# Projection of attention in a new order, squares and rotation by pairs of tiles, one block with attention

### Which function is being tuned?

```python
c_q = _rms(x @ W_DQ, q_ln_w)                  # 64 latent columns
q_nope, q_rope = c_q @ W_UQ, c_q @ W_QR       # 8 heads, 32 + 32 columns each
c_kv = _rms(x @ W_DKV, kv_ln_w)               # 128 latent columns
k_nope, v = c_kv @ W_UK, c_kv @ W_UV          # 2 key/value heads
k_rope = x @ W_KR
q_rope, k_rope = _apply_rope(q_rope, cos, sin), _apply_rope(k_rope, cos, sin)
q, k = _rms(concat(q_nope, q_rope), q_head_norm_w), _rms(concat(k_nope, k_rope), k_head_norm_w)
scores = einsum('bhqd,bhkd->bhqk', q, k) * HD ** (-0.5)
attn_out = einsum(softmax(causal(scores)), v) + x @ W_VR
h = h + attn_out @ W_O
```

### Which lines change?

Squares move from GpSimd to ScalarE, two tiles in one instruction; rotation and the sum of squares take two tiles of a quad in one instruction (tiles 0 and 2, then 1 and 3); the residual becomes a step of its own. GpSimd only gathers, all 32 tiles at once. The order of the steps in each engine's program is new, and three quads of statistics and two of normalization come ahead of the loop. `front` and `attend` share one block: GpSimd starts attention when the rms of the first quad is there, TensorE's scores wait for the last residual, and the sums, root and reciprocal of the last quad's heads are done within attention's steps 0 and 1. Buffers of attention that are written early are allocated outside of both.

```diff
+        def square(act, n):
+            if in_range(n, TILES):
+                act.wait_ge(roped, n + 2)
+                after(act, head_sums, n - 2)
+                act.activation(sq[:, n % 4:n % 4 + 2], qk[:, both(n)], ACT.Square).then_inc(squared, 2)
+        def sum_up(dve, n):
+            if in_range(n, TILES):
+                dve.wait_ge(squared, n + 2)
+                dve.tensor_reduce(hs[:, n // QUAD % 2, both_in_quad(n), :], sq[:, n % 4:n % 4 + 2], AX.X, ALU.add
+                                  ).then_inc(head_sums, 2)
...
-            def square(n):
-                pool.wait_ge(roped, n + 1)
-                after(pool, head_sums, n - 3)
-                pool.tensor_tensor(sq[:, n % 4], qk[:, tile_of(n)], qk[:, tile_of(n)], ALU.mult).then_inc(squared, 1)
-            for q in range(3):
-                gather(q)
-            for q in range(QUADS):
-                gather(q + 3)
-                for n in range(q * QUAD, (q + 1) * QUAD):
-                    square(n)
+            for t in range(TILES):
+                pool.indirect_dma_start(h[:, t, :], None, mixed_rows,
+                                        bass.IndirectOffsetOnAxis(ap=source[:, t:t + 1], axis=0)
+                                        ).then_inc(rows_back[t // QUAD], 16)
...
@@ ScalarE @@
             root_x(0)
             norm_x(0)
-            for s in range(QUADS + 2):
+            copy_x(0)
+            root_x(1)
+            norm_x(1)
+            for s in range(QUADS + 1):
                 first = (s - 1) * QUAD
+                square(act, first - 2)
                 copy_tile(first)
                 copy_tile(first + 1)
-                copy_x(s)
-                root_x(s + 1)
+                root_heads(act, s - 2)
+                copy_c(s)
                 copy_tile(first + 2)
                 copy_tile(first + 3)
-                copy_c(s)
-                norm_x(s + 1)
+                square(act, first)
+                copy_x(s + 1)
                 root_kv(s)
-                root_heads(s - 2)
+                root_x(s + 2)
+                norm_x(s + 2)
+            square(act, TILES - 2)
...
@@ VectorE @@
             def rotate(n):
                 if in_range(n, TILES):
...
+                    parity = tile_of(n) % 2
+                    pair = qk[:, both(n)]
+                    after(dve, roped, n)
+                    dve.tensor_tensor(turned_sin[:, :, :, 0:half], pair[:, :, :, DN + half:HD], sin[:, :, :, 0:half],
                                       ALU.mult)
+                    dve.tensor_tensor(turned_sin[:, :, :, half:DR], pair[:, :, :, DN:DN + half], sin[:, :, :, half:DR],
                                       ALU.mult)
+                    link(dve.tensor_tensor(turned_cos[:], pair[:, :, :, DN:HD], cos, ALU.mult))
+                    dve.tensor_tensor(pair[:, :, :, DN:HD], turned_cos[:], turned_sin[:], ALU.add).then_inc(roped, 2)
...
             statistics(0)
             deviations(0)
-            for s in range(QUADS + 2):
+            statistics(1)
+            deviations(1)
+            latent_means(0)
+            latent_rms(0)
+            statistics(2)
+            deviations(2)
+            for s in range(1, QUADS + 1):
                 first = (s - 1) * QUAD
-                rotate(first)
-                rotate(first + 1)
-                statistics(s + 1)
-                sum_up(first - 2)
-                sum_up(first - 1)
-                head_means(s - 2)
-                rotate(first + 2)
-                rotate(first + 3)
-                deviations(s + 1)
-                sum_up(first)
-                sum_up(first + 1)
-                latent_means(s)
-                latent_rms(s)
-                head_rms(s - 2)
+                sum_up(dve, first - 4)
+                sum_up(dve, first - 2)
+                head_means(dve, s - 2)
+                residual(first)
+                residual(first + 1)
+                rotate(first)
+                statistics(s + 2)
+                head_rms(dve, s - 2)
+                residual(first + 2)
+                residual(first + 3)
+                latent_means(s)
+                rotate(first + 2)
+                latent_rms(s)
+                deviations(s + 2)
+            sum_up(dve, TILES - 4)
             settle()
...
@@ TensorE @@
+            turn_x(0)
             for s in range(QUADS + 1):
                 first = (s - 1) * QUAD
                 pair(first)
-                turn_x(s)
+                latents(s)
                 pair(first + 2)
-                latents(s)
                 sums(s)
+                turn_x(s + 1)
...
@@ attend @@
-        block = ctx.enter_context(nc.Block(name="attend"))
...
@@ ScalarE, step @@
                 exps(u - 1, (r - 1) % 4, range(0, FIRST_EXPS))
+                if isinstance(u, int) and u == 0:
+                    last_head_roots(act)
@@ GpSimd @@
+            pool.wait_ge(rms_ready, 1)
             norm_qk(0, 0)
             norm_qk(1, 1)
@@ VectorE, step @@
                 statistics(u - 5, (r - 5) % 4)
+                if isinstance(u, int) and u == 0:
+                    last_head_sums(dve)
+                if isinstance(u, int) and u == 1:
+                    last_head_rms(dve)
@@ TensorE @@
             turn_k(0, 0)
             turn_q(0, 0)
+            pe.wait_ge(res_added, TILES)
             all_steps(pe, step)
```

More of the change, by code:

```diff
@@ L164, in lm_tower @@
                 rms = mid.enter_context(nc.sbuf_tensor("rms", [P, TILES, NH], F32))
-                front(nc, h, ident, ones, w, w_loaded, wsum, rsum, source, mixed_rows, stored, rows_back, qk, v_all, rms)
-                attend(nc, h, ident, causal, w["out"], w["k_scale"], qk, v_all, rms, mv)
+                qkn = mid.enter_context(nc.sbuf_tensor("qkn", [P, 2, NH, HD], F32))
+                v_s = mid.enter_context(nc.sbuf_tensor("v_s", [P, 2, 2, KV * HD], F32))
+                q_t = mid.enter_context(nc.sbuf_tensor("q_t", [P, 2, GROUP, P], F32))
+                k_t = mid.enter_context(nc.sbuf_tensor("k_t", [P, 2, SEQ], F32))
+                neg_max = mid.enter_context(nc.sbuf_tensor("neg_max", [P, 4, HEADS], F32))
+                rowsum = mid.enter_context(nc.sbuf_tensor("rowsum", [P, 4, HEADS], F32))
+                rinv = mid.enter_context(nc.sbuf_tensor("rinv", [P, 4, HEADS], F32))
+                rms_ready = mid.enter_context(nc.semaphore("rms_ready"))
+                res_added = mid.enter_context(nc.semaphore("res_added"))
+                block = mid.enter_context(nc.Block(name="front_attend"))
+                last_heads = front(nc, block, mid, h, ident, ones, w, w_loaded, wsum, rsum, source, mixed_rows, stored, rows_back,
+                                   qk, v_all, rms, rms_ready, res_added)
+                attend(nc, block, mid, h, ident, causal, w["out"], w["k_scale"], qk, v_all, rms, rms_ready, res_added,
+                       qkn, v_s, q_t, k_t, neg_max, rowsum, rinv, mv, *last_heads)
         with ExitStack() as last:
@@ L758, in _, with front @@
             engine_program(pe, "pe", body)
-def front(nc, h, ident, ones, w, w_loaded, wsum, rsum, source, mixed_rows, stored, rows_back, qk, v_all, rms):
+def front(nc, block, signals, h, ident, ones, w, w_loaded, wsum, rsum, source, mixed_rows, stored, rows_back, qk, v_all,
+          rms, rms_ready, res_added):
     QUADS = TILES // QUAD
@@ L777, in sem @@
         def sem(name):
-            return ctx.enter_context(nc.semaphore("p_" + name))
+            return signals.enter_context(nc.semaphore("p_" + name))
         vr_t = sb("vr_t", [P, GROUP, DIM])
@@ L827, in front @@
         tile_copied = sem("tile_copied")
-        res_added = sem("res_added")
         roped = sem("roped")
@@ L833, in front, with both, both_in_quad, root_heads @@
         h_rooted = sem("h_rooted")
-        block = ctx.enter_context(nc.Block(name="front"))
         def tile_of(n):
             return n // QUAD * QUAD + ORDER[n % QUAD]
+        def both(n):
+            first = tile_of(n)
+            return slice(first, first + 3, 2)
+        def both_in_quad(n):
+            return slice(ORDER[n % QUAD], ORDER[n % QUAD] + 3, 2)
+        def square(act, n):
[3 more added lines that the diff above has]
+                act.activation(sq[:, n % 4:n % 4 + 2], qk[:, both(n)], ACT.Square).then_inc(squared, 2)
+        def root_heads(act, q):
+            if in_range(q, QUADS):
+                act.wait_ge(hs_ready, q + 1)
+                act.activation(h_root[:], hs[:, q % 2], ACT.Sqrt).then_inc(h_rooted, 1)
+        def sum_up(dve, n):
[3 more added lines that the diff above has]
+                                  ).then_inc(head_sums, 2)
+        def head_means(dve, q):
+            if in_range(q, QUADS):
+                b = q % 2
+                dve.wait_ge(head_sums, (q + 1) * QUAD)
+                dve.scalar_tensor_tensor(out=hs[:, b, :, 0:HEADS], in0=hs[:, b, :, 0:HEADS], scalar=1.0 / HD,
```

(48 more changed lines are left out.)

### Where does the old version spend its time?

One profiled execution on the slowest core, in us unless ns is written; L12 is line 12 of the kernel. 1 busy time (PEld: TensorE's weight loads), 2 busy tenths in 40 slices (PEclk: granted clock), 3 DMA queues, 4 the chain that ended last, 5 costly groups with the idle time before them and its releaser, 6 DMA issues.

```text
span 1967.2 us, 28778 instructions
## 1 busy us (share of the span) xinstructions
PE 1805.4 (92%) x8438; PEld 1439.0 (73%) x8438; DVE 1778.7 (90%) x2271; ACT 1458.1 (74%) x2616; POOL 722.3 (37%) x471
## 2 busy tenths in 40 slices
PE   6467669997689999999999999999999999999998
PEld 4344446665468888888888888788888888888887
DVE  8558878884979999999999999899999999999997
ACT  2144557886868888888888888788888888888886
POOL 4255356663223333333333333233333333333330
PEclk9967779999589999999999999999999999999999
DMA  7500000000133333333333332233333333333331
GB/s 217 147 27 16 1 1 1 0 0 22 62 113 129 114 126 118 122 120 120 127 113 127 113 132 108 107 111 129 114 126 117 123 122 118 124 116 128 111 124 47
DMA packets 105256, 191.45 MB, mean 97 GB/s; under 512 B 13558, under 2 KB 86246, under 8 KB 88550
## 3 DMA queue, kind: packets, MB, share of 16 engines
q1 hardware_dynamic: 103166, 186.77, 27.1%
q0 software_dynamic: 2048, 4.20, 0.7%
HBM read 179.40 MB, written 11.53 MB: 97 GB/s over the span
## 4 chain that ended last, share of the span: by engine, by line
PE 71%; DVE 0%; issue 0%; POOL 0%; ACT 0%; DVEq 0%; ACTq 0%; POOLq 0%
PE f_ps_h L1916 12%; PE f_ps_h L1918 12%; PE f_ps_h L1917 12%; PE f_ps_y L1927 12%; PE f_ps_y L1929 12%; PE f_ps_y L1928 12%; PE f_ps_y L1943 0%; DVE s_lo L1872 0%; DVE scaled L1866 0%; PE f_ps_h L1954 0%; ACT act_out L1826 0%; POOL w_lo L1730 0%; DVEq L1746 0%; POOL w_hi L1728 0%; PE f_ps_h L1898 0%
## 5 line engine op out<-in xcount | busy, mean ns | idle before, releaser
L1826 ACT ACTIVATE act_out<-f_ps_h,b_t 128x512 f32<-128x512 f32 x1024 | 649.7, 686 | 265.7 <-PE f_ps_h L1918 265.6
L1866 DVE TENSOR_TENSOR scaled<-act_out,c_row 128x1024 f32<-128x1024 f32 x512 | 753.1, 1471 | 41.2 <-ACT act_out L1826 40.6
L1872 DVE TENSOR_TENSOR s_lo<-scaled,s_hi 128x1024 fp32r<-128x1024 f32 x512 | 672.8, 1314 | 0.1
L1834 ACT ACTIVATE s_hi<-scaled 128x1024 fp32r<-128x1024 f32 x512 | 542.1, 1059 | 2.0 <-DVE scaled L1866 1.5
L1728 POOL CAST w_hi<-w_raw 128x512 fp32r<-128x512 f32 x128 | 200.7, 1568 | 909.6 <-PE f_ps_y L1929 895.8
L1927 PE MATMUL f_ps_y<-s_hi,w_hi 128*128 128x512 f32 x1024 | 398.7, 389 | 3.0 <-DVE s_lo L1872 3.0
L1916 PE MATMUL f_ps_h<-x_hi,w_hi 128*128 x1024 | 399.8, 390 | 1.1 <-DVE b_t L1856 0.6
L1917 PE MATMUL f_ps_h<-x_lo,w_hi 128*128 x1024 | 399.1, 390 | 0.0
L1918 PE MATMUL f_ps_h<-x_hi,w_lo 128*128 x1024 | 399.1, 390 | 0.0
L1929 PE MATMUL f_ps_y<-s_hi,w_lo 128*128 128x512 f32 x1024 | 398.4, 389 | 0.0
L1928 PE MATMUL f_ps_y<-s_lo,w_hi 128*128 128x512 f32 x1024 | 398.4, 389 | 0.0
(11 more groups left out here) (220 smaller groups left out, 1575.3 us busy)
## 6 DMA issues: line engine op xcount, KB each, us to landing
c_row<-comb_rows SPq DMA_DIRECT2D x128, 1024.0 KB, 4.7
w_raw<-in_w SPq DMA_DIRECT2D x256, 128.0 KB, 4.1
by_slot<-b_zeros SPq DMA_DIRECT2D x1, 3072.0 KB, 13.3
b_gauss_s<-by_slot SPq DMA_DIRECT2D x12, 256.0 KB, 5.6
mixed_rows<-mixed SPq DMA_DIRECT2D x12, 256.0 KB, 2.2
out<-h SPq DMA_DIRECT2D x8, 256.0 KB, 4.6
cent<-in_centers SPq DMA_DIRECT2D x1, 1536.0 KB
neg_prec<-in_logvar SPq DMA_DIRECT2D x1, 1536.0 KB
```

Source lines behind the costliest of these rows:

```text
L1826: last = act.activation(act_out[:, r % 2, c, :], ps_h[:, r % 2, c, :], ACT.Gelu, bias=b1_t[:, c, bass.ds(e, 1)])
L1834: act.activation(s_hi[:, r % RING], scaled[:, r % RING], ACT.Copy).then_inc(hi_ready, 1)
L1866: dve.tensor_tensor(scaled[:, r % RING], act_out[:, r % 2], c_row[:, k, g * GT:(g + 1) * GT].unsqueeze(1).broadcast_to([P, HC, GT]), ALU.m ...
L1872: dve.tensor_tensor(s_lo[:, r % RING], scaled[:, r % RING], s_hi[:, r % RING].bitcast(F32), ALU.subtract).then_inc(lo_ready, 1)
```

### How fast was the old version?

| what | value |
| --- | --- |
| median of 3 runs | 1970.97 us (1968.58 to 1971.7) |
| the profiled execution, its own time | 1968.94 us |
| its span in the trace | 1967.2 us |
| projection, first to last copy of a product out of PSUM | 120.7 to 243.8 us |
| first instruction of attention | 254.57 us |
| busy 180 to 200 us: PE, DVE, ACT, POOL | 11.91, 17.73, 11.20, 8.83 us |
| busy 220 to 240 us: PE, DVE, ACT, POOL | 15.29, 16.64, 10.47, 6.26 us |
| granted clock of PE, 120 to 240 us, by stretches of 20 us | 0.69, 0.74, 0.83, 0.83, 0.77, 0.80 |

### Faster or slower?

New time over old: 0.9875, so faster.

The changed kernel takes 1944.91 us (median of 4 runs, 1942.9 to 1946.55), against 1969.78 us for the kernel before in the same rounds: a ratio of 0.9875, 95% interval 0.9857 to 0.9894, or 25 us less. The forecast was 1951 us with a range of 1942 to 1961.

What follows compares the result with a forecast made beforehand. The prediction took VectorE to bound the projection at 15.9 us a quad. Projection 15 us gained, start 3 lost, seam 6 gained were summed as 18 to 20 us, so 1951 us, range 1942 to 1961.

Steps and rivals of the forecast that it cites:

- the term for the projection: Projection stage: about 2 us a quad, or 15 us over the stage, come off, not the 29 us VectorE loses.
- VectorE bounds the projection: Projection: VectorE, busy nearly 90% of each stretch, sets the pace at 15.9 us a quad, part of that no work.
- The pace before, 15.9 us a quad: Projection of the kernel before: 123.1 us over 31 tiles, times 4, gives 15.9 us a quad.
- The ring forecast for the new order: Changed projection loop: ScalarE's normalize, square, copies, then VectorE's residuals, rotations, statistics, deviations, back to normalize; about 14 us a quad.
- its own terms (15 - 3 + 6): Whole kernel: 15 us gained in the projection, 3 lost at the start, 6 gained at the seam; 18 to 20 us.
- The hold-ups: VectorE in the projection: without GpSimd's squares the first sine product gives back 16 us and the tiny shift about 6.
- 29 us of VectorE's work: Projection: VectorE's total loss of work from vanished hold-ups and rotation by pairs, about 29 us, not all reaching the end.
- ScalarE's squares: ScalarE in the projection: 16 squares of 1280 columns, an estimated 1.3 us each, 21 us in all.
- Pairs, perhaps 7 us: VectorE's rotation: two tiles in one instruction save fixed cost, up to 10 us, perhaps 7 as neighbours already overlap.
- The seam, 5 to 7 us: Last copy's end to attention's first mask, 15.1 us before: about 8 us remain, 2 us paid within attention; 5 to 7 saved.
- The start, 3 us lost: Start of the projection: first copies wait behind the third quad's statistics and normalization, losing about 3 us.
- The way to slower: Projection: ScalarE's squares and TensorE at half clock make the ring longer than 16.5 us a quad; 1976 us; slower 0.03.

### Why was the prediction right in the time and wrong in the bound?

The forecast of 1951 us lay 6 us above the measured 1944.91 us, and its range of 1942 to 1961 us held it. That was in part luck: the term for the projection was 9.7 us too small, and other terms took a part of it back.

- **Main cause.** Most of the 25 us (ratio 0.9875) comes from two things that pay in full only together: the squares left GpSimd, so VectorE's two-input instructions are no longer held, and the new order took ScalarE's wait for the next quad's variances (a root of 0.2 us, held up 4.3 us) out of the way of its copies. With the squares on ScalarE alone the old kernel took 1967.67 us against 1970.9 (3 us by the ratio, 0.9984); with the small root moved behind the copies alone, 1963.27 us (6 us, 0.9969); with both, and nothing else of the change, 1949.01 us (21 us, 0.9894). The common block adds 3.5 to 5.3 us and the work by pairs 3 to 4, and a later start takes some back. With the squares put back on GpSimd the changed kernel took 1958.22 us, 13 us more, but a good part of that is a queue: the first square then waited behind all 32 gathers, and one quad alone took 9 us longer.
- **"VectorE bounds the projection": wrong.** This first step of the prediction failed. VectorE was busy nearly 90% of each stretch, but with its busy time cut from 15.1 to 12.2 us a quad by the squares on ScalarE, the old loop still took 17.5 us a quad, against 17.3. The pace was set by a ring in which VectorE had only about 6 us: two copies, two rotations and statistics, the root, two more copies and the latents' copies on ScalarE, then, after TensorE's wait of 5.0 us, sums and products at a granted clock of 0.50. Busy time that includes hold-ups looked like a full engine.
- **The pace before, 15.9 us a quad: mis-sized.** The prediction took the average from the first copy to the last, which counts the short last quads; the steady quad was 17.3 us. The ring forecast for the new order, 14 us, was near the 13.4 measured. So a quad gained 3.9 us and not 2, and the projection 24.7 us and not 15. That term missed by 9.7 us, more than the whole forecast did; the start and the rest of the span took about 2 us back, and the forecast of 1951 us took off 20 us where its own terms (15 - 3 + 6) add up to 18.
- **The hold-ups: right in size.** 16 us in the first sine product and 6 us in the shift, the tiny instruction ahead of ScalarE's normalization, were forecast to vanish. The shift went from a mean of 1228 ns to 163, the sine product to its undisturbed time. That 29 us of VectorE's work would not all arrive was forecast from the new ring; what the runs show is that in the old order nearly none of it arrives (3 us). The Trainium skill's page "SBUF — State Buffer", section "Who interferes with whom", says that a VectorE instruction with two inputs in SBUF contends with a GpSimd instruction that reads SBUF, that the port pair they share is an exclusive lock, and that the order of issue, not the shape, decides who is blocked. The trace agrees: a VectorE instruction of four elements that began 0.05 us after a square of GpSimd took 2.28 us beside the square's 2.32, and 0.16 us without it. The page also says that ScalarE never waits on another engine for SBUF; the trace does not speak against it, as ScalarE's squares of 1280 columns, with VectorE at work beside them, kept to 1252 to 1326 ns.
- **ScalarE's squares: right.** 1.3 us a pair and 21 us in all were forecast, 1.28 us and 20.5 us measured.
- **Pairs, perhaps 7 us: right as work, half of it at the end.** Rotation and sums tile by tile in the changed kernel took 1948.91 us, 3 to 4 us more, with intervals that touch, while VectorE's busy time grew by 1.1 us a quad.
- **The seam, 5 to 7 us: right.** From the last copy's end to the first mask of attention it fell from 15.1 to 7.4 us, and 1.8 us went back to the last head sums within attention, which leaves 6.0. With front and attention in two blocks again the changed kernel took 1950.21 us, 3.5 us more by the ratio and 5.3 by the medians.
- **The start, 3 us lost: 1.8 measured**, from the first gather to the first copy; 2.1 us more had already been lost before the first gather in the profiled execution. No run isolates that, and it need not belong to the change: in the eight kernels' profiles the first gather starts at 97.6 to 100.1 us.
- **The way to slower did not come.** It needed ScalarE's squares and a half clock to stretch the ring beyond 16.5 us. The squares do lie on the new ring: in the turn that was followed, VectorE waits 1.54 us for a square. But it took 13.4 us a quad all the same, and the granted clock of the steady quads was 0.87, against 0.77 before.

What stays open: what would shorten the 13.4 us that are left. VectorE is busy 10.5 us of it and ScalarE 10.4; in the turn that was followed the ring closes through VectorE's work, the normalization and one square, and a side path of residual, products and copies is 0.81 us longer than VectorE's own work beside it. TensorE waits for residuals 16.9 us in five quads. No run takes anything off this ring.

### What carries over to other kernels?

An engine that is busy 90% of a stretch need not bound it: follow one turn of the loop from an instruction to the same instruction in the next turn, and look for a small instruction that waits for another stage ahead of large ones that do not. When one fix gives nearly nothing, try it together with the fix for the next wait, since 3 us and 6 us made 21 us here. Take the period of a loop from steady turns, not from first to last divided by the count: here that gave 15.9 us where a steady turn took 17.3. And when a run undoes one part of a change, look for what else moves with it, as the squares here came to stand behind the gathers.

### What did the hardware show beyond the forecast?

- The hold-up did not depend on the size of the held instruction: beside a square of 2.32 us one of 4 elements a partition took 2.28 us, and beside squares of 1.25 us one of 4 elements took 1.23 us and one of 160 took 1.34 (0.16 and 0.32 undisturbed). Statistics and reductions, with one input, ran beside GpSimd's squares without stretching: four statistics took 0.87 us beside a square in the old kernel and 0.86 us after, and two sums of squares 1.54 us both beside a square of GpSimd and in the old kernel with the squares on ScalarE.
- GpSimd does two tiles' squares in 2.32 us and one tile's in 1.25; ScalarE in 1.28 and 0.77 us.
- TensorE ran the same 12 small sums at two clocks: after 5 us without work at a granted clock of 0.50, in 2.6 us, and right behind other products at 1.00, in 1.4 us.
